# A load one place earlier: the load of x behind the store of the turned edge ends in SyncE's order

**Profiler page.** One profiled execution on the slowest core, in us unless ns is written; L12 is line 12 of the kernel. 1 busy time (PEld: TensorE's weight loads), 2 busy tenths in 40 slices (PEclk: granted clock), 3 DMA queues, 4 the chain that ended last, 5 costly groups with the idle time before them and its releaser, 6 DMA issues. The chain is left out here.

```text
span 3674.9 us, 67244 instructions
## 1 busy us (share of the span) xinstructions
PE 3117.1 (85%) x18439; PEld 2629.3 (72%) x18439; DVE 2900.6 (79%) x5977; ACT 2246.3 (61%) x4514; POOL 2408.6 (66%) x2429
## 2 busy tenths in 40 slices
PE   0899999999999999999999994499999801667986
PEld 0688888888888888888888884388888700336775
DVE  3588888888888888888888886788888655876887
ACT  0677777777777777777777773255555400664554
POOL 0577776767767677767777772266666573776886
PEclk8899999999999999999999997699999955998999
DMA  2333333333333333333433332134443332764443
GB/s 56 105 121 125 129 133 127 121 123 131 131 128 121 124 132 130 128 121 124 138 130 121 124 125 75 51 115 117 119 122 119 101 96 78 222 208 136 147 151 99
DMA packets 280905, 450.15 MB, mean 122 GB/s; under 512 B 34568, under 2 KB 195899, under 8 KB 280712
## 3 DMA queue, kind: packets, MB, share of 16 engines
q1 hardware_dynamic: 247882, 366.78, 29.8%
q0 software_dynamic: 32928, 82.38, 7.4%
HBM read 198.58 MB, written 258.02 MB: 124 GB/s over the span
## 5 line engine op out<-in xcount | busy, mean ns | idle before, releaser
L1381 POOL TENSOR_TENSOR dense_elu_lo<-dense_elu,dense_elu_hi 128x512 fp32r<-128x512 f32 x392 | 528.6, 1356 | 262.0 <-ACT dense_elu_hi L1314 261.5
L1200 PE MATMUL bank<-w_part,dense_elu_hi 128*128 128x256 f32 x1568 | 441.9, 282 | 0.0
L1201 PE MATMUL bank<-w_part,dense_elu_lo 128*128 128x256 f32 x1568 | 439.9, 281 | 0.0
L1199 PE MATMUL bank<-w_part,dense_elu_hi 128*128 128x256 f32 x1568 | 439.5, 280 | 0.0
L1371 POOL TENSOR_TENSOR dense_ve_rstd_shift<-dense_ve_rstd_shift,minus_half 128x4 f32<-128x4 f32 x392 | 399.3, 1019 | 32.7
L1164 PE MATMUL bank<-dense_xt_hi,w1n_part 128*128 128x512 f32 x784 | 320.6, 409 | 5.4 <-DVE dense_xt_lo L1455 5.0
L1166 PE MATMUL bank<-dense_xt_hi,w1n_part 128*128 128x512 f32 x784 | 312.1, 398 | 0.0
L1165 PE MATMUL bank<-dense_xt_lo,w1n_part 128*128 128x512 f32 x784 | 311.2, 397 | 0.0
L1314 ACT ACTIVATE dense_elu_hi<-dense_elu 128x512 fp32r<-128x512 f32 x392 | 244.4, 624 | 95.7 <-DVE dense_elu L1475 95.7
L1200 PEld LDWEIGHTS bank<-w_part,dense_elu_hi 128*128 128x128 f32 x1568 | 294.7, 188 | 8.8
L1201 PEld LDWEIGHTS bank<-w_part,dense_elu_lo 128*128 128x128 f32 x1568 | 296.5, 189 | 0.0
(11 more groups left out here) (325 smaller groups left out, 10606.8 us busy)
## 6 DMA issues: line engine op xcount, KB each, us to landing
dense_x<-in_x SPq DMA_DIRECT2D x97, 512.0 KB
h_dram<-dense_h SPq DMA_DIRECT2D x97, 512.0 KB, 4.2
x_dram<-dense_y SPq DMA_DIRECT2D x97, 512.0 KB, 3.3
out<-dense_v SPq DMA_DIRECT2D x97, 512.0 KB, 2.7
ht_dram<-dense_ends_t SPq DMA_DIRECT2D x98, 256.0 KB, 2.0
gat_messages_ht<-ht_dram SPq DMA_DIRECT2D x98, 256.0 KB
x_own_dram<-dense_edge_ends SPq DMA_DIRECT2D x98, 128.0 KB, 2.8
ends_dram<-gat_messages_ends SPq DMA_DIRECT2D x98, 128.0 KB, 1.7
```

Source lines behind the costliest of these rows:

```text
L1199: pe.matmul(part, hi[:, m, 2 * q + r, :], w[0][:, m, 0:D], start=False, stop=False)
L1200: pe.matmul(part, hi[:, m, 2 * q + r, :], w[1][:, m, 0:D], start=False, stop=False)
L1201: last = pe.matmul(part, lo[:, m, 2 * q + r, :], w[0][:, m, 0:D], start=False, stop=(r == 1 and m == chunks - 1))
L1381: pool.tensor_tensor(elu_lo[s][:, m, :, 0:p], elu[s][:, m, :, 0:p], elu_hi[s][:, m, :, 0:p].bitcast(F32), ALU.subtract)\
```

**Old kernel.**

| | us |
|---|---|
| time, median of 3 (3695.43 to 3709.24) | 3695.89 |
| profiled execution, its own time | 3676.64 |
| span of the profile | 3674.9 |
| TensorE matmul busy, whole span | 3117.1 (85%) |
| VectorE busy | 2900.6 (79%) |
| GpSimd busy | 2408.6 (66%) |
| ScalarE busy | 2246.3 (61%) |

**Task.**

```python
def _layernorm(x, axis=-1, eps=1e-05):
    m = jnp.mean(x, axis=axis, keepdims=True)
    v = jnp.var(x, axis=axis, keepdims=True)
    return (x - m) / jnp.sqrt(v + eps)

# layer 0: two GAT convolutions with self loops
h = layernorm(x) * ln_w + ln_b
h = elu(gat_conv(h, W1, 8 heads of 64))
x1 = _layernorm(x + gat_conv(h, W2, 1 head of 256))
# layer 1: message passing and an MLP
z = x1 + segment_sum(relu(x1[src] + edge_attr), dst)
h = relu(z @ W1 + b1) @ W2 + b2
out = _layernorm(x1 + layernorm(x1 + relu(h), gamma, beta))
```

**Modification.** In SyncE's order the load moves from ahead of the store of x1 to between the stores of the turned ends and of the terms. The lags of all stores grow by one step, the load's stays 0. In the cycle of steps, the load of a group thus stands behind the turned store of two groups before, and ahead of terms, out and h2 that it stood behind.

```diff
-            each_group(sp, (0, load), (4, store_x1), (1, store_own), (1, store_turned), (1, store_terms),
-                           (7, store_out), (3, store_h2))
+            each_group(sp, (5, store_x1), (2, store_own), (2, store_turned), (0, load), (2, store_terms),
+                           (8, store_out), (4, store_h2))
```

**Effect.** Change in run time: -1.7%.

With the change the kernel takes 3637.56 us (median of 4, 3634.71 to 3646.15); the kernel before, run beside it, 3702.26 us (median of 4). The ratio is 0.9829, 95% interval 0.9805 to 0.9853: faster by 1.7%, about 65 us. That is beyond the range forecast (3,646 to 3,702 us), on the side forecast.

What follows compares the result with a forecast made beforehand. TensorE was taken to bound the dense stage. A gain of 15 us per 1,000 us over about 2,080 us gave 31 us, less some 5 us for the out store: 3,670 us forecast, range 3,646 to 3,702.

Steps and rivals of the forecast that it cites:

- TensorE sets the pace: Dense stage: TensorE is busy for 977.72 of the 1,000 us read, at the full granted clock.
- the wait recorded ahead of turning x: Dense stage: TensorE waits 22.3 us per 1,000 us in 18 turns of x or x1; shortening another engine gives no more.
- The load can go some 4.4 us earlier: SyncE's order: the load, issued at 1202.10 us, can go at about 1197.65; x lands well before its sums start.
- 18 turns gain 0.84 us each: TensorE's 18 turns that wait 1.24 us each get x1's low part about 0.84 us earlier: 15 us per 1,000 us.
- From the sums of x on, VectorE works without another wait as large: VectorE, from the sums of x to x1's low part: no other wait as large, so TensorE gains about 0.84 us.
- 5 us off for the out store: Some 5 us taken off the gain, as the out store, 0.41 us late, gets a load just ahead of it.
- The feared way to a slower kernel: Out store up to 2.7 us later, VectorE losing 1.8 us net in 97 groups: near 3,870 us; slower given 0.09.
- at most 46 us: Upper limit of the gain over the dense stage of about 2,080 us, where 31 us was expected.

**Why the prediction was right in its direction and too small in its size.**

The main cause: the earlier load takes away VectorE's wait for x, and with it a hold-up that this wait set off. In each step VectorE has four "gain" operations (v less its mean, times gamma; usually 0.48 us each), and GpSimd makes the low part of elu by a subtraction on 128x512 elements (1.41 us in the steps shown). Whenever x was 0.84 us or more late, the last gain operation started inside GpSimd's subtraction and took 1.5 us instead of 0.48. This used up what VectorE was ahead of TensorE, and TensorE, which sets the pace, waited as long as x had been late. With the change TensorE is busy for all of the 1,000 us that were read (977.72 before), and the kernel went from 3702.26 to 3637.56 us. With every transfer left in its old place and only VectorE's wait for x taken away (its sums taken from the group before), the kernel took 3641.94 us, beside 3706.41 for the kernel before in that session: 64 us. With the wait kept and only the overlap taken away (GpSimd's subtraction held until the gain operations were done), it took 3663.72 us: 43 us, about two thirds, though the interval leaves room for 30 to 49.

- That TensorE sets the pace: right. That the wait recorded ahead of turning x (TensorE's transposes) is all that can be won: too low. The wait is gone, 22.3 us per 1,000 us, but in the same 1,000 us TensorE does 6398 matmuls instead of 6237, which is 2.6% more.
- The load can go some 4.4 us earlier, and x is then in time: right. In the steps shown it moved from 4.83 us behind the turned store's issue to 0.60 us, and VectorE waits for x in none of the steady steps.
- 18 turns gain 0.84 us each, 15 us per 1,000 us: this step failed. 0.84 us is the mean over all 44 waits for x, and it was set against 18 turns that are not average. They were just the turns behind the latest x: in the steady steps of the trace before (300 to 2,130 us), the 32 steps with a held-up gain operation had an x 1.23 us late in the mean, the other 52 one of 0.48 us. The whole 22.3 us per 1,000 us came back, as in these turns TensorE's wait was x's lateness, to within 0.04 us.
- From the sums of x on, VectorE works without another wait as large, so that lateness reaches TensorE directly: wrong. Lateness up to 0.83 us reached TensorE not at all; above it there was a loss of 1.04 us (1.52 - 0.48) on the way. A held-up operation counts as busy and stands in no list of waits; it showed only as a gain operation of 1.5 us among those of 0.48.
- 5 us off for the out store: not needed. VectorE's wait for it grew from 18.7 to 27.8 us per 1,000 us, and TensorE waited for none of it. The feared way to a slower kernel, a load that holds up the out store by 2.7 us, didn't come: the longest of these waits in that stretch is 1.2 us.
- The base was a quick execution. The forecast's "at most 46 us" was read from a trace with 39.4 us of TensorE's wait in 33 turns over the whole dense stage. A second trace of the kernel before has 52.6 us in 43 turns, and dense ended 14.7 us later there.
- Each such wait also cost about 0.17 us beyond itself: from one turn of x to the next, less the wait, takes TensorE 21.42 us in the steps with a wait (mean of 42 steady ones, second trace) and 21.25 us in each of 85 steps after the change. What in these steps takes the 0.17 us is not shown. With 43 x 0.17 = 7.3 us the sum for the second trace is 59.9 us; dense ends 62.2 us earlier with the change than there (2284.0 - 2221.8).

Why the held-up operation waits for GpSimd's is not shown by a run that isolates it; shown is that in each of the 32 steps it ended 0.28 to 0.29 us behind it, and that keeping the two apart removes the hold-up. The operands bear on it too. A gain operation has two tensors in SBUF. In all steady steps of that trace 388 VectorE operations with one tensor in SBUF and one in PSUM started inside such a subtraction; they took 0.67 to 0.71 us, and others of the same kinds 0.66 to 0.71. The Trainium skill, page SBUF — State Buffer, section Who interferes with whom, states that a VectorE instruction with two SBUF inputs contends with a GpSimd instruction that reads SBUF; by the same page of the Trainium skill, section SBUF: two separate sides, the one that starts first has the ports they share for the whole instruction, and the other is blocked. The trace agrees for this pair: the gain operation reads v and gamma from SBUF, started 0.17 us after GpSimd's and ended 0.28 us behind it.

**What to carry to other kernels.**

A wait's mean is not its price: match the waits of the engine that sets the pace, one by one, with the lateness in the same step, as they may come from the late tail alone (here 18 of 44). Look also at operations whose duration jumps (a maximum of 1539 ns beside a median of 480), since a held-up operation is booked as busy. And a load that the pace hangs on is worth a place in its queue's order where its buffer is just free, ahead of stores that nobody waits for soon: here this gave 1.7%.

**What the runs showed of the hardware.**

A gain operation of VectorE (two SBUF tensors, 128x256) that started 0.03 us or more into GpSimd's 128x512 subtraction was held until that had ended: 32 of 32 in the steady steps of the trace before, 42 of 42 in the second trace of that kernel, at 1.50 to 1.55 us instead of 0.48. When the gain operation came first, at 1212.77 us, with GpSimd's starting 0.21 us behind, VectorE lost nothing. GpSimd's subtraction can lose instead: in the ten steady steps of these two traces where both started within 0.02 us of each other the gain operation was not held, and the subtraction took 1.62 to 1.65 us, beside a median of 1.29 to 1.30 and at most 1.52 where it overlapped no gain operation.

GpSimd's small power operation on 128x2 elements ran beside gain operations as well, and didn't hold them up:

```profile
1189.58 2.71 DVE L1519 SCALAR_TENSOR_TENSOR dense_v<-dense_v,dense_sums,gamma 128x256 f32<-128x256 f32 x4
1189.68 0.94 POOL L1407 TENSOR_TENSOR dense_ends_rstd<-dense_ends_ve,minus_half 128x2 f32<-128x2 f32 x1 [1.09 <-DVE dense_ends_ve L1542]
```

The first three of these four operations, 1.19 us together up to the fourth's start at 1190.77, are at their usual pace, though GpSimd's 0.94 us lie among them; in the steady steps of this trace 168 gain operations started inside that power operation, and none took more than 0.51 us. The Trainium skill, page SBUF — State Buffer, section SBUF: two separate sides, speaks of the whole instruction; for this one, as far as GpSimd's recorded start and end go, the measurement differs.
